# Delta-rule chunk trip: VectorE scales the transposed values and keys earlier in its order

## The chip, the cores and the metric

One core of one Trainium2 chip runs the whole program in one launch. The metric is the device time of an execution in microseconds, taken as the median of several executions. For the kernel before, three executions gave a median of 3739.74 us (3733.02 to 3745.26). One further execution was profiled: it took 3757.32 us, of which 3755.3 us is the span of the trace.

## The reference, cut to what matters

The program is two transformer layers on 8 sequences of 512 tokens with 512 channels. The change lies in the first part, a gated delta-rule attention with 6 heads of 64 channels:

```
for each token t, per head:
    S = S * exp(g_t)
    u = b_t * (v_t - k_t S)
    S = S + k_t^T u
    o_t = (q_t * scale) S
out = (rmsnorm(o) * o_norm_w * silu(gate)) @ Wo
```

A feed-forward block with ternary weights, a rotary attention and a feed-forward block with 4-bit weights follow. They are not touched.

## The kernel before, in words

The delta part works on one sequence per trip, eight trips in all, and cuts a sequence into TT = 4 chunks of 128 tokens. The recurrence inside a chunk is rewritten as a triangular system. Per head it needs a strictly lower block `NL` (decay times key-key products, line 1234), an attention block `AT` (decay times key-query products, line 1239), the values `vn` scaled by the key norm (line 1246) and the keys `kd` scaled by the remaining decay (line 1250). All four are prepared one sequence ahead: while the four chunks of sequence i are run through the recurrence, the same four chunks of sequence i + 1 (`nxt`) get their `NL`, `AT`, `vn` and `kd`. The inverses of the triangular blocks are built between two such chunk stages, together with the projections and convolutions of the next sequence.

Each engine runs its own program in the written order, and a wait holds up everything behind it on that engine. In the chunk stage, for chunk c, the orders are these.

TensorE (lines 863 to 877): `state_products` (L731: keys and queries times the state S, after S and, from the second chunk on, the output `o` of the chunk before are ready), `first_products` (L631, two of the three head pairs), `turn_values` (transposes of the values into PSUM bank 0 and of the keys into bank 1, L647 and L650), `solve` (L742, L745, after the right side `rhs`), `last_products` (L631, the third head pair), `outputs` (L753 the state update, then L757 the output), and `differences` of the next chunk (L623, L624). `differences` writes banks 0 and 1 again, and so it waits until `vn` and `kd` have been read out of them:

```python
                if c >= 1:
                    wait(pe, ev["vn_ready"], i, c)
                    wait(pe, ev["kd_ready"], i, c)
```

ScalarE: `solution` (L975, copies the solved block to SBUF, where `outputs` reads it) and `decays` (L938, the exponential E of the differences, which waits for `AT` of the chunk before, since that reads E).

VectorE (lines 1377 to 1399): `right_side` (L1291 twice, then L1295), `decay_state` (L1298), `lower_blocks` (six L1224 into `NL`; the third pair waits for `last_products`), `new_state` (L1303, after the state update), `output` (L1307, after the output matmuls), in the first chunk `key_decay` (L1217), then `scaled_values` (L1246), `scaled_keys` (L1250), `attention_blocks` (six L1224 into `AT`). Behind these stand fillers: in chunk 0 the residual of the sequence before (L281, from the second trip on), in chunk 1 the layer norm of the sequence after next (L196, while there is one), and in chunks 0 to 2 a row sum (L1143).

GpSimd prepares the decay rows `rg` for the next `differences` (L1063) and squares `o` (L1070).

At the end of the stage TensorE goes on to the transposes of the next layer norm (L219). The second waits for `vn`, the third for `kd`, the fourth for `AT`; then come the rows of the small inverses (L663). Before the first trip, `begin` prepares all four chunks of sequence 0 in a chain of their own.

Of the kernel before, what the change touches and what calls it, by code (L numbers as in the profile page):

```python
# [302 lines left out]
NG = 3  # L303
# [28 lines left out]
def delta_attention(nc, consts, a, load_x, store_x, seqs=SEQS):  # L332
# [12 lines left out]
    with ExitStack() as ctx:  # L345
# [140 lines left out]
        def wait(eng, event, i, k=None):  # L486
            eng.wait_ge(event.sem, event.upto(i, k))

        def at(i, d):

            return i + d if isinstance(i, int) else (i[0], i[1] + d)
# [11 lines left out]
        def by_head(ap):  # L503
            return ap.rearrange("p (h f) -> p h f", f=GD)

        def spread(ap, n=GD):

            return ap.unsqueeze(2).broadcast_to([P, ap.shape[1], n])
# [618 lines left out]
        def _(dve):  # L1127
# [3 lines left out]
            def front(i):  # L1131
                load_wait(i)
                for t in range(TT):
                    ln.take_stats(dve, i, t)
                ln.take_root(dve, i)

            def normalise(i):
                for t in range(TT):
                    ln.apply(dve, i, t)
# [40 lines left out]
            def convolve(i, n, bank):  # L1180
                wait(dve, ev["tap0"], i, n + 1)
                for back in range(1, TAPS):
                    if back > 1:
                        wait(dve, ev["conv"], i, 3 * n + back - 1)
                    ac = acc[:, n % 2, back:T]
                    dve.scalar_tensor_tensor(out=ac, in0=B[bank][:, 0:T - back], scalar=taps[:, n, TAPS - 1 - back:TAPS - back], in1=ac,  # L1186
                                             op0=ALU.mult, op1=ALU.add).then_inc(ev["conv"].sem, 1)
# [27 lines left out]
            def key_decay(i, chain):  # L1215
                wait(dve, ev["ex_ready"], i)
                chain.link(dve.tensor_tensor(kdc[:, :, :], er[:, :, :], cj[:, :, :], ALU.mult))  # L1217
                chain.close()

            def scaled_pair(out, coef, c, u, half):  # L1220
                bank, sl = KQ_AT[u]
                for p in range(2):
                    h = 2 * u + p
                    ins = dve.scalar_tensor_tensor(out=out[:, c * GH + h, :], in0=E[:, p, u, :], scalar=coef[:, c, h:h + 1],  # L1224
                                                   in1=B[bank + p][:, sl.start + half * P:sl.start + (half + 1) * P], op0=ALU.mult, op1=ALU.mult)
                return ins

            def lower_blocks(i, c):
                wait(dve, ev["e_ready"], i, 2 * c + 2)
                wait(dve, ev["kk_ready"], i, 2 * c + 1)  # L1230
                for u in range(NG):
                    if u == NG - 1:
                        wait(dve, ev["kk_ready"], i, 2 * c + 2)
                    ins = scaled_pair(NL, ncj, c, u, 1)
                ins.then_inc(ev["nl_ready"].sem, 1)

            def attention_blocks(i, c):
                for u in range(NG):
# [3 lines left out]
            def scaled_values(i, c):  # L1242
                if c == 0:
                    wait(dve, ev["nk_ready"], i)
                wait(dve, ev["v_turned"], i, c + 1)
                dve.tensor_tensor(by_head(vn[:, c, :]), by_head(B[0][:, 0:GW]), spread(nk[:, c, :]), ALU.mult).then_inc(ev["vn_ready"].sem, 1)  # L1246

            def scaled_keys(i, c):
                wait(dve, ev["k_turned"], i, c + 1)
                dve.tensor_tensor(by_head(kd[:, c, :]), by_head(B[1][:, 0:GW]), spread(kdc[:, c, :]), ALU.mult).then_inc(ev["kd_ready"].sem, 1)  # L1250
# [49 lines left out]
            def new_state(i, c):  # L1300
                wait(dve, ev["ds_done"], i, c + 1)
                wait(dve, ev["t3_ready"], i, c + 1)
                dve.tensor_tensor(S[:, :, :], t3[:, :, :], re_ps[:, 0:GC * GD].rearrange("p (k f) -> p k f", k=GC), ALU.add).then_inc(ev["s_ready"].sem, 1)  # L1303

            def output(i, c):
                wait(dve, ev["os_done"], i, c + 1)
                dve.tensor_tensor(o[:, c, :], t2, qs_ps[:, 0:GW], ALU.add).then_inc(ev["o_ready"].sem, 1)  # L1307

            def begin():
                dve.tensor_copy(X8[:, :, 0:1], eye8[:, 0:1].unsqueeze(1).broadcast_to([P, MATS, 1])).then_inc(preset, 1)  # L1310
                dve.memset(PB[:, :, :, :], 0.0).then_inc(preset, 1)
                front(0)
                normalise(0)
                ln.cut_lo(dve, 0)
                for n in range(NPJ):
                    convolve(0, n, RING[n % 3])
                key_query_norms(0)
                gate_inputs(0)
                chain = log_decay(0)
                coefficients(0, 0, chain)  # L1320
                if seqs > 1:
                    front(1)
                    normalise(1)
                key_decay(0, chain)
                for c in range(TT):
                    lower_blocks(0, c)
                    attention_blocks(0, c)
                    scaled_values(0, c)
                    scaled_keys(0, c)
                dve.wait_ge(preset, 2)  # L1330

            def trip(i, par, first, last, ahead):
                nxt, prv, other = at(i, 1), at(i, -1), 1 - par
                if not first:
                    square_sum(prv, TT - 1)
                    output_scales(prv, other)
                if not last:
                    ln.cut_lo(dve, nxt)
                small_inverses(i)
                if not first:  # L1340
                    scale_output(prv)
                clear_state(i)
                if not last:
                    convolve(nxt, 0, 0)
                if ahead:
                    front(at(i, 2))
                if not last:
                    convolve(nxt, 1, 1)
                    convolve(nxt, 2, 5)
                cut_p(i, 3)  # L1350
                if not first:
                    cut_output(prv)
                merge(i, 3)
                if not last:
                    convolve(nxt, 3, 0)
                cut_p(i, 4)
                if not last:
                    convolve(nxt, 4, 1)
                merge(i, 4)
                if not last:  # L1360
                    convolve(nxt, 5, 5)
                merge(i, 5)
                if not last:
                    gate_inputs(nxt)
                if not first:
                    post_stats(prv)
                if not last:
                    convolve(nxt, 6, 0)
                    chain = log_decay(nxt)
                    convolve(nxt, 7, 1)  # L1370
                    key_query_norms(nxt)
                if not first:
                    post_normalise(prv)
                if not last:
                    convolve(nxt, 8, 5)
                    coefficients(nxt, other, chain)
                for c in range(TT):
                    right_side(i, c, par)
                    if c + 1 < TT:
                        decay_state(i, c, par)  # L1380
                    if not last:
                        if c == 0:
                            wait(dve, ev["p_done"], i)
                        lower_blocks(nxt, c)
                    if c + 1 < TT:
                        new_state(i, c)
                    output(i, c)
                    if not last:
                        if c == 0:
                            key_decay(nxt, chain)  # L1390
                        scaled_values(nxt, c)
                        scaled_keys(nxt, c)
                        attention_blocks(nxt, c)
                    if not first and c == 0:
                        post_add(prv)
                    if ahead and c == 1:
                        normalise(at(i, 2))
                    if c + 1 < TT:
                        square_sum(i, c)
                if last:  # L1400
                    square_sum(i, TT - 1)
                    output_scales(i, par)
                    scale_output(i)
                    cut_output(i)
                    post_stats(i)
                    post_normalise(i)
                    post_add(i)
# [1326 lines left out]
```

## Time and profile before

| what | us |
|---|---|
| median of three executions | 3739.74 |
| profiled execution | 3757.32 |
| its span | 3755.3 |
| busy TensorE, of the span | 3175.1 (85%) |
| busy VectorE, of the span | 2142.1 (57%) |
| chunk stage of the fourth trip, from its first L1291 to the first of the next stage | 666.00 to about 716 |

The page says how long each engine was busy and, per group of instructions, what ended its idle time. The timeline says the same for single instructions: start, duration, engine, line, output and inputs, and in brackets the idle time before it with what ended it. Consecutive VectorE instructions overlap a little in the record: an instruction with a duration of 0.55 us starts the next about 0.47 us after itself. The stage of the change runs seven times with the next sequence's preparation and once, in the last trip, without.

### The profile page before, as it was taken

To read this page: it belongs to the slowest core of one execution; us is meant where nothing else is said; L and a number is where in the kernel's file an instruction comes from. 1 tells how busy PE (TensorE), PEld (TensorE's weight loads), DVE (VectorE), ACT (ScalarE), POOL (GpSimd) and SP (SyncE) were. 2 spreads that over 40 slices of the span, in tenths; PEclk is the share of its full clock that TensorE was granted. 3 is DMA by queue.
4 is the path that set the end of the run, shared out by engine and by line. 5 is a ranking of instruction groups with operands and counts; after the bars stand their busy time and mean duration, and the time that the engine had idled before them with its cause. 6 is when DMAs were issued, how large, how long until landed. Compare 5 with 4: busy or idle time off the path is not lost. (4 is left out here: it accounts for less than half of the span.)

```text
span 3755.3 us, 70754 instructions
## 1 busy us (share of the span) xinstructions
PE 3175.1 (85%) x28608; PEld 1800.4 (48%) x28608; DVE 2142.1 (57%) x4148; ACT 1131.8 (30%) x2102; POOL 924.2 (25%) x716
## 2 busy tenths in 40 slices
PE   4899989999898629999977787788778679999998
PEld 2566767667677404444433343334333334444443
DVE  5555654755643377888875656666665564322332
ACT  3234233232330134333324233323422332222221
POOL 0121111211211107777750111111011042111111
PEclk9899889899997659999988898889889889999999
DMA  2000110110000060000000000000000050000000
GB/s 84 13 13 2 36 35 2 35 35 2 24 19 8 23 235 1 0 0 0 0 20 1 1 2 1 1 1 1 1 1 1 4 121 27 11 11 11 11 11 23
DMA packets 40853, 78.02 MB, mean 21 GB/s; under 512 B 4104, under 2 KB 8968, under 8 KB 40584
## 3 DMA queue, kind: packets, MB, share of 16 engines
q1 hardware_dynamic: 40584, 74.06, 6.1%
q8 instruction: 215, 3.52, 0.4%
q14 instruction: 54, 0.44, 0.0%
HBM read 57.27 MB, written 16.78 MB: 20 GB/s over the span
## 5 line engine op out<-in xcount | busy, mean ns | idle before, releaser
L2596 DVE SCALAR_TENSOR_TENSOR fp_h<-fp_up,fp_silu 128x512 f32<-128x512 f32 x88 | 60.9, 692 | 396.1 <-issue 196.3
L2210 DVE TENSOR_REDUCE ra_mx<-ra_s 128x1 f32<-128x128 f32 (+3 forms) x512 | 227.1, 485 | 99.4 <-PE ra_s L1959 93.9
L2100 ACT ACTIVATE ra_prob<-ra_t 128x512 f32<-128x512 f32 (+3 forms) x512 | 196.7, 439 | 149.6 <-PE ra_t L1984 145.6
L2552 POOL TENSOR_TENSOR fp_h_lo<-fp_h,fp_h_hi 128x512 f16<-128x512 f32 x88 | 109.3, 1242 | 516.7 <-ACT fp_h_hi L2528 516.7
L1186 DVE SCALAR_TENSOR_TENSOR da_acc<-da_b,da_taps,da_acc 128x511 f32<-128x511 f32 (+2 forms) x216 | 160.4, 745 | 115.6 <-ACT da_acc L905 110.0
L1608 PE MATMUL tf_y<-tf_w,tf_h_hi 128*128 128x512 bf16 x512 | 195.1, 381 | 32.0 <-DVE tf_h_lo L1731 31.9
L1956 PE MATMUL ra_s<-ra_kT,ra_qT 64*128 64x128 f16 (+3 forms) x512 | 92.8, 359 | 137.8 <-DVE ra_mx L2210 127.1
L1686 POOL TENSOR_TENSOR tf_sq<-tf_h 128x512 f32<-128x512 f32 x120 | 178.1, 1484 | 84.4 <-DVE tf_h L1726 83.3
L1629 PE MATMUL tf_z<-tf_xT_hi,tf_w 128*128 128x512 f16 x512 | 195.9, 383 | 1.4 <-DVE tf_xT_lo L231 1.4
L1630 PE MATMUL tf_z<-tf_xT_lo,tf_w 128*128 128x512 f16 x512 | 195.6, 382 | 0.0
L1609 PE MATMUL tf_y<-tf_w,tf_h_lo 128*128 128x512 bf16 x512 | 194.6, 380 | 0.0
L1691 POOL TENSOR_TENSOR tf_total<-tf_total,tf_sq 128x512 f32<-128x512 f32 x120 | 170.2, 1418 | 9.4
L1726 DVE TENSOR_TENSOR tf_h<-tf_relu 128x512 f32<-128x512 f32 x128 | 136.5, 1067 | 52.9 <-ACT tf_relu L1657 49.9
L1657 ACT ACTIVATE tf_relu<-tf_z 128x512 f32<-128x512 f32 x128 | 76.4, 597 | 292.3 <-PE tf_z L1630 276.2
L1997 PE MATMUL ra_at<-ra_prob,ra_val 128*32 128x512 f32 (+3 forms) x1024 | 162.5, 462 | 0.0
L2000 PE MATMUL ra_den<-ra_prob,ra_tally 128*32 128x512 f32 (+3 forms) x1024 | 162.4, 462 | 0.0
L2477 PE MATMUL fp_gate<-fp_xT_hi,fp_w_hi 128*128 128x512 f16 x352 | 135.8, 386 | 22.1 <-ACT fp_silu L2524 19.2
L700 PE MATMUL da_b<-da_X,da_PB 64*64 64x32 f32 x2304 | 154.0, 232 | 0.2
L702 PE MATMUL da_b<-da_PB,da_X 64*64 64x32 f32 x2304 | 153.8, 231 | 0.0
L1915 PE MATMUL ra_t<-rw_w_hi,ra_xT_hi 128*128 128x512 f16 x384 | 145.6, 379 | 1.4 <-DVE ra_xT_lo L231 1.4
L2132 POOL TENSOR_TENSOR ra_prob<-ra_prob,ra_table 128x256 f32<-128x256 f32 x64 | 60.7, 948 | 349.1 <-DVE ra_prob L2185 349.1
L1916 PE MATMUL ra_t<-rw_w_lo,ra_xT_hi 128*128 128x512 f16 x384 | 145.5, 379 | 0.0
(377 smaller groups left out, 8242.2 us busy)
## 6 DMA issues: line engine op xcount, KB each, us to landing
fp_words<-fp_words SPq DMA_DIRECT2D x33, 256.0 KB
da_x_in<-x SPq DMA_DIRECT2D x8, 1024.0 KB, 5.6
da_x_res<-x SPq DMA_DIRECT2D x8, 1024.0 KB, 5.5
mixed<-da_x_res SPq DMA_DIRECT2D x8, 1024.0 KB, 4.3
io_x<-mixed SPq DMA_DIRECT2D x8, 1024.0 KB, 13.3
out<-io_x SPq DMA_DIRECT2D x8, 1024.0 KB, 4.3
fp_scl<-fp_scales SPq DMA_DIRECT2D x33, 128.0 KB
tq_stage<-W_fc_T SPq DMA_DIRECT2D x16, 256.0 KB, 5.5
```

Of the source, the lines that this page charges most:

```text
L700: pe.matmul(bank[r, q * 32:(q + 1) * 32], PB[r, g, q, :], sides(X[:, m:m + 1, :], n, 1)[r, 0], start=True, stop=True)
L1186: dve.scalar_tensor_tensor(out=ac, in0=B[bank][:, 0:T - back], scalar=taps[:, n, TAPS - 1 - back:TAPS - back], in1=ac, op0=ALU.mult, op1=A ...
L1608: pe.matmul(y_ps[t][:, :], hh[:, n % 2, tok], w2[:, n, :], start=(n == 0), stop=False)
L1609: mm = pe.matmul(y_ps[t][:, :], hl[:, n % 2, tok], w2[:, n, :], start=False, stop=(n == HC0 - 1))
L1629: pe.matmul(z_ps[n % 2][:, :], w1[:, k, hid], ln.hi[:, k, :], start=(k == 0), stop=False)
L1630: mm = pe.matmul(z_ps[n % 2][:, :], w1[:, k, hid], ln.lo[:, k, :], start=False, stop=(k == KC - 1))
L1686: pool.tensor_tensor(total[:, :] if n == 0 else sq[:, :], h[:, n % 2, :], h[:, n % 2, :], ALU.mult).then_inc(ev["sq_ready"].sem, 1)
L1691: pool.tensor_tensor(total[:, :], total[:, :], sq[:, :], ALU.add).then_inc(ev["total_ready"].sem, 1)
L1997: pe.matmul(at_ps[a_ * HD:(a_ + 1) * HD, k * P:T], val[:, k, 2 * j + e, :], wedge(j, e, k), start=(k == 0), stop=(k == TT - 1))
L2000: mm = pe.matmul(den_ps[b * HD:(b + 1) * HD, k * P:T], tally[:, g, :], wedge(j, e, k), start=(g == 0 and k == 0), stop=(g == QUADS - 1 and ...
L2100: act.activation(wedge(j, e, k), t_ps[step(j, k, e) % RING][:, k * P:T], ACT.Exp, scale=SCORE_SCALE).then_inc(ev["exp_done"].sem, 1)
L2210: dve.reduce_max(mx[:, j % 2, t, e:e + 1], s_ps[e][:, 0:(t + 1) * P], AX).then_inc(ev["mx_ready"].sem, 1)
```

## The change

`lower_blocks` takes the head pairs it works on. In the chunk stage VectorE now runs the first two pairs, then (in chunk 0) `key_decay`, then `scaled_values`, then the third pair, then `new_state`, `scaled_keys`, `output` and `attention_blocks`. The wait for `rhs_ready` ahead of `scaled_values` is for VectorE's own L1295, which reads the row of `vn` that is overwritten. `begin` calls `lower_blocks` with all three pairs, and there the wait for the second set of products now stands ahead of the first pair.

```diff
-            def lower_blocks(i, c):
+            def lower_blocks(i, c, pairs):
                 wait(dve, ev["e_ready"], i, 2 * c + 2)
-                wait(dve, ev["kk_ready"], i, 2 * c + 1)
-                for u in range(NG):
-                    if u == NG - 1:
-                        wait(dve, ev["kk_ready"], i, 2 * c + 2)
+                wait(dve, ev["kk_ready"], i, 2 * c + (2 if NG - 1 in pairs else 1))
+                for u in pairs:
                     ins = scaled_pair(NL, ncj, c, u, 1)
-                ins.then_inc(ev["nl_ready"].sem, 1)
+                if NG - 1 in pairs:
+                    ins.then_inc(ev["nl_ready"].sem, 1)
...
-                    lower_blocks(0, c)
+                    lower_blocks(0, c, range(NG))
...
-                        lower_blocks(nxt, c)
+                        lower_blocks(nxt, c, range(NG - 1))
+                        if c == 0:
+                            key_decay(nxt, chain)
+                        wait(dve, ev["rhs_ready"], i, c + 1)
+                        scaled_values(nxt, c)
+                        lower_blocks(nxt, c, (NG - 1,))
                     if c + 1 < TT:
                         new_state(i, c)
+                    if not last:
+                        scaled_keys(nxt, c)
                     output(i, c)
                     if not last:
-                        if c == 0:
-                            key_decay(nxt, chain)
-                        scaled_values(nxt, c)
-                        scaled_keys(nxt, c)
                         attention_blocks(nxt, c)
```

## Rows read from the trace of the kernel before

**Rows 1.** The page's first line; windows: length, busy by engine (PE first), clock, DMA.
```profile
span 3755.3 us, 70754 instructions
...
666.00:719.00 53.00, 45.72 (x460) 34.40 (x460) 36.81 (x97) 8.46 (x15) 9.54 (x7) 0.85 0.18 61
1238.00:1300.00 62.00, 36.77 (x264) 33.93 (x264) 20.47 (x39) 3.15 (x6) 12.57 (x9) 0.50 0.09 35
```

**Rows 2.** Line 623 (differences): what ended its engine's idle time (us, times).
```profile
  DVE da_kd L1250: 46.1, 24
```

**Rows 3.** Timeline of VectorE, fourth trip, chunk 1 and the start of chunk 2.
```profile
679.39 0.56 DVE L1291 TENSOR_TENSOR da_decayed<-da_recur,da_eg 128x384 f32<-128x384 f32 x1 [0.68 <-PE da_qs L731]
...
683.66 0.61 DVE L1224 SCALAR_TENSOR_TENSOR da_NL<-da_E,da_ncj,da_b 128x128 f32<-128x128 f32 x2 [1.36 <-PE da_b L631]
...
685.65 0.55 DVE L1307 TENSOR_TENSOR da_o<-da_decayed,da_qs 128x384 f32<-128x384 f32 x1 [1.12 <-PE da_qs L757]
686.12 0.55 DVE L1246 TENSOR_TENSOR da_vn<-da_b,da_nk 128x384 f32<-128x384 f32 x1
...
687.05 1.63 DVE L1224 SCALAR_TENSOR_TENSOR da_AT<-da_E,da_cj,da_b 128x128 f32<-128x128 f32 x6
...
691.58 0.54 DVE L1143 TENSOR_REDUCE da_ms<-da_sq 128x6 f32<-128x384 f32 x1
692.52 0.56 DVE L1291 TENSOR_TENSOR da_decayed<-da_recur,da_eg 128x384 f32<-128x384 f32 x1 [0.40 <-PE da_qs L731]
```

**Rows 4.** Timeline of TensorE in the same chunk: last products, output matmuls, differences.
```profile
682.91 0.70 PE L631 MATMUL da_b<-da_qk 64*128 64x256 f32 x4
...
684.06 1.55 PE L757 MATMUL da_qs<-da_decayed,da_AT 128*128 128x64 f32 x12
687.28 0.32 PE L623 MATMUL da_b<-da_future,const_ident 128*128 128x384 bf16 x1 [1.67 <-DVE da_kd L1250]
```

**Rows 5.** Timeline of VectorE, fourth trip, chunk 0.
```profile
670.51 0.60 DVE L1224 SCALAR_TENSOR_TENSOR da_NL<-da_E,da_ncj,da_b 128x128 f32<-128x128 f32 x2 [1.59 <-PE da_b L631]
...
672.50 0.56 DVE L1307 TENSOR_TENSOR da_o<-da_decayed,da_qs 128x384 f32<-128x384 f32 x1 [1.12 <-PE da_qs L757]
672.97 0.18 DVE L1217 TENSOR_TENSOR da_kdc<-da_er,da_cj 128x24 f32<-128x24 f32 x1
...
674.21 1.63 DVE L1224 SCALAR_TENSOR_TENSOR da_AT<-da_E,da_cj,da_b 128x128 f32<-128x128 f32 x6
...
678.16 0.55 DVE L1143 TENSOR_REDUCE da_ms<-da_sq 128x6 f32<-128x384 f32 x1
```

**Rows 6.** Timeline of VectorE, fourth trip, around chunk 2's end.
```profile
699.84 0.55 DVE L1307 TENSOR_TENSOR da_o<-da_decayed,da_qs 128x384 f32<-128x384 f32 x1 [1.12 <-PE da_qs L757]
...
706.41 0.56 DVE L1291 TENSOR_TENSOR da_decayed<-da_recur,da_eg 128x384 f32<-128x384 f32 x1 [3.08 <-PE da_qs L731]
```

**Rows 7.** Timeline of TensorE, end of the fourth trip: fourth transpose.
```profile
715.26 0.66 PE L219 MATMUL da_b<-const_ident,da_ln_x 128*128 128x128 f32 x4 [0.89 <-DVE da_AT L1224]
```

**Rows 8.** Timeline of VectorE, sixth trip: chunk 2 (full clock), chunk 0 (half clock).
```profile
961.58 0.56 DVE L1291 TENSOR_TENSOR da_decayed<-da_recur,da_eg 128x384 f32<-128x384 f32 x1
...
970.21 0.55 DVE L1307 TENSOR_TENSOR da_o<-da_decayed,da_qs 128x384 f32<-128x384 f32 x1 [2.39 <-PE da_qs L757]
...
995.89 0.55 DVE L1307 TENSOR_TENSOR da_o<-da_decayed,da_qs 128x384 f32<-128x384 f32 x1 [1.12 <-PE da_qs L757]
...
1000.83 0.56 DVE L1291 TENSOR_TENSOR da_decayed<-da_recur,da_eg 128x384 f32<-128x384 f32 x1 [1.45 <-PE da_qs L731]
```

**Rows 9.** Timeline of VectorE, last trip, chunk 1.
```profile
1251.50 0.54 DVE L1291 TENSOR_TENSOR da_decayed<-da_recur,da_eg 128x384 f32<-128x384 f32 x1
...
1260.62 0.56 DVE L1307 TENSOR_TENSOR da_o<-da_decayed,da_qs 128x384 f32<-128x384 f32 x1 [2.39 <-PE da_qs L757]
```

**Rows 10.** Timeline before the first trip: VectorE and TensorE, chunk 0 of sequence 0.
```profile
104.97 1.64 DVE L1224 SCALAR_TENSOR_TENSOR da_NL<-da_E,da_ncj,da_b 128x128 f32<-128x128 f32 x6 [9.04 <-PE da_b L631]
...
102.82 2.42 PE L631 MATMUL da_b<-da_qk 64*128 64x256 f32 x12
```

## The prediction
> **What bounds the kernel now.** I read the page first: a span of 3755.3 us [rows 1], in which no engine is busy all the time, so the stage of the change has to be read by itself. The windows come next. The chunk stage of the fourth trip lasts some 50 us and runs with a granted clock of 0.85, which is a mix of the two levels, 2.4 and 1.2 GHz; TensorE is busy 45.7 of 53 us there and VectorE 36.8 [rows 1]. Neither is full, so the stage is a chain that passes between engines, and the third view, the wait list of line 623, shows where it passes: TensorE stood idle 46.1 us in 24 places until `scaled_keys` (L1250) had read bank 1 [rows 2]. Three of the 24 are in `begin`, 21 in the chunk stages (three handovers in each of seven trips). Last I read one chunk in the two timelines side by side. TensorE ends its output matmuls at 684.06 + 1.55 = 685.61 and starts `differences` at 687.28, 1.67 us later [rows 4]. In between VectorE adds the output (685.65), scales the values (686.12) and then the keys [rows 3]. State products of the next chunk stand behind `differences` on TensorE, and VectorE's next right side waits for them (0.40 us at 692.52) [rows 3]. So today the end of a chunk is: output matmuls, three VectorE instructions, differences, state products, right side. I call the time from L1307 to the next L1291 the handover, and the time from L1291 to L1307 the front half.
>
> **The change, part by part.**
>
> *The front half keeps its length.* `vn` now sits ahead of the third pair of `NL`. That pair sat idle 1.36 us for the last products in chunk 1 and 1.59 us in chunk 0 [rows 3, 5]. `vn` takes 0.55 us alone. In chunk 0 L1217 comes on top with its own completion: L1217, `vn` and `kd` take 674.21 - 672.97 = 1.24 us there, `vn` and `kd` take 687.05 - 686.12 = 0.93 in chunk 1, so L1217 is 0.31. 0.55 to 0.86 us fits into 1.36 to 1.59 us: nothing is paid. The values it reads are transposed ahead of the solve, so its wait is over before the third pair's can be. `kd` now sits between the new state and `output`, where VectorE was idle 1.12 us for the output matmuls [rows 3, 5]; 0.55 us fits. The wait for `rhs_ready` is for an instruction that has four or more others behind it; I cost it at nothing. If both covers were gone it would be 2 x 0.5 x 21 = 21 us. The new state itself stays where it is.
>
> *The handover loses a wait.* With `vn` and `kd` read early, `differences` can start as soon as the output matmuls end: 1.67 us earlier in rows 4. Rows 2 give 1.92 us as the mean of all 24, with the three of `begin` in it, so 1.7 us is the value for a chunk stage. The state products still need `output`, whose 0.55 us is shorter than `differences`, so that wait is hidden. What is late next is either the same TensorE chain, 1.7 us earlier, or VectorE's own work behind `output`:
> - Chunk 0: the handover was 679.39 - 672.50 = 6.89 us [rows 3, 5]. TensorE's path becomes 6.89 - 1.7 = 5.2. VectorE's work ended at 678.16 + 0.55 = 678.71, 6.21 after `output`, and loses the stretch from 672.97 to 674.21, 1.24 us [rows 5]: 4.97. TensorE still decides, gain 1.7 us. Seven trips: 11.9 us.
> - Chunk 1: the handover was 692.52 - 685.65 = 6.87 [rows 3]. TensorE's path becomes 5.17, but VectorE's work ended at 691.58 + 0.54 = 692.12, 6.47 after `output`, and loses only 687.05 - 686.12 = 0.93: 5.54. So VectorE, with its layer norm, becomes the bound; the gain is 1.33 us here and 0.93 where VectorE has no idle time today. I take 1.15 for the six trips that have this filler and 1.7 for the seventh: 8.6 us.
> - Chunk 2: 706.41 - 699.84 = 6.57, with VectorE idle 3.08 us at the end of it [rows 6]. Nothing on VectorE is in the way: gain 1.7, seven times, 11.9 us.
>
> *The end of the stage.* The fourth transpose of the next layer norm waits 0.89 us for `AT` [rows 7], and the rows of the small inverses come behind it. `AT` moves up by the 0.93 us that `vn` and `kd` took [rows 3]. The earlier transposes no longer wait for `vn` and `kd`, so the fourth starts with `AT`: 7 x 0.9 = 6.3 us.
>
> *The preparation of sequence 0.* `begin` now waits for all products ahead of the first pair. The first pair started at 104.97, while the twelve matmul records end at 102.82 + 2.42 = 105.24 [rows 10], 0.27 us later, and a little for the signal. The bounds are nothing (if the exponential is later) and the whole of the last products, 0.70 us [rows 4], each four times. I take 0.4 x 4 = 1.6 us lost, as the nearest row has it.
>
> *Sum.* 11.9 + 8.6 + 11.9 + 6.3 - 1.6 = 37 us, at the clock of this execution. The profiled execution becomes 3757.3 - 37 = 3720; against the median of 3739.7 the same 37 us (0.5% between the two changes it by 0.2) gives 3702 us. A measurement of this kernel tells about 0.3% from no change, 11 us.
>
> *The clock.* The gain is not paid at a fixed clock. A handover at 2.4 GHz lasts 1000.83 - 995.89 = 4.94 us and one mostly at 1.2 GHz 6.57 [rows 8, 6]; a front half lasts 685.65 - 679.39 = 6.26 us at 2.4 GHz, 970.21 - 961.58 = 8.63 us when partly at 1.2 [rows 3, 8], and 1260.62 - 1251.50 = 9.12 us in the last trip, whose window has a granted clock of 0.50 with TensorE busy 36.8 of 62 us [rows 9, 1]. So the stage that keeps TensorE busier has the higher clock. The change closes one pause of 1.7 us per chunk, and where VectorE becomes the bound it opens a smaller one ahead of the solve. That can go either way, and both are rivals below. The sum takes the clock as it was.
>
> The Trainium skill, "TensorE: Matmul & The Clock Gate", section "HAM oscillation — how this bites in real kernels", says that pauses between bursts of matmuls bring the engine back to half clock, so that each next burst begins slow. By that rule alone, closing the pauses would give the first rival's 3680 us instead of the sum's 3702. The traces bear it out in part: 0.85 with short pauses against 0.50 with long ones.
>
> **The rivals.**
>
> *The clock rises to 2.4 GHz through the stage.* Then a trip's three chunks take 3 x 6.26 + 4.97 + 5.54 + (4.94 - 1.7) = 32.5 us against 706.41 - 666.00 = 40.4 now [rows 1, 3, 5, 6, 8]: 7.9 us, with the end 8.8, seven times 62, less 1.6: 60 us, 3680 us. For it: idle time of 3 x 1.7 in 40.4 us goes, an eighth. Against it: the front half of rows 8's chunk 0 slowed down at the start of a stage, where no wait for `kd` stands ahead of it.
>
> *The slow stretches move onto the front half.* Today they fall mostly on differences and state products, right behind the pause. If the new pause ahead of the solve draws them onto solve and outputs in the twelve or so handovers where VectorE comes close to being the bound (chunks 0 and 1 of six trips), each costs 8.63 - 6.26 = 2.4 us [rows 3, 8]: 29 us of the 37 go, and 3731 us is left, no change by the measurement.
>
> *Slower: the whole stage falls to half clock.* The mechanism is the same gate, its place all 21 chunks. A front half is then 9.1 us, with the last products doubled 9.8 [rows 9, 4], a handover 2 x 3.24 = 6.5: three chunks 48.9 against 40.4 us, 8.5 worse, 7.6 with the end. On a line between this and the full clock (8.8 better), the change loses from a share of 54% at half clock on, a granted clock of about 0.73, against 0.85 now [rows 1]. At 0.65 it loses 2.7 us a trip: with `begin` 20 us, 3760 us. Against it: more work per microsecond, not less.
>
> *The wait passes on.* `differences` could wait for GpSimd's decay rows or for something else as long as before, or the moved instructions eat their cover; then 3740 us. Against it: those rows are made an entire chunk ahead.
>
> **How the numbers follow.** Forecast 0.62, full clock 0.15, slow stretches on the front half 0.13, slower 0.06, wait passes on 0.04. The forecast's own range is 3690 to 3714. The range for 8 in 10 takes in the full clock below, with a few us for the spread of the executions, and most of the way to the second rival above: 3672 to 3724. Faster by over 0.3%: 0.62 + 0.15 + about half of the second rival's 0.13 = 0.83; within 0.3%: the other half and the last rival, 0.11; slower: 0.06.
>
> **What would show it.** In the changed kernel, L1246 stands in front of the third `NL` pair and L1250 right before L1307, both without moving L1307 against its L1291 (6.26 us at full clock). L623 has no wait left for L1250 in the chunk stages (46.1 us shrinks to the three of `begin`). Handovers shorten to about 5.0 to 5.2, 5.5 and 3.2 to 4.9 us; behind chunk 1 L1291 follows the row sum with no idle time. The fourth transpose no longer waits for L1224. I am wrong if L1307 moves back, if L623 waits for another thing, or if the granted clock of the stage leaves 0.80 to 0.90.

## The result, and the profile of the changed kernel

Over 22 executions of each kernel the changed one has a median of 3736.1 us against 3753.7: ratio 0.9949, 95% interval 0.9933 to 0.9965. So it is faster by 0.35% to 0.67%, some 19 us, where 37 were forecast. The three executions shown ahead of the prediction were quick ones; 3753.7 is the better figure for the kernel before, so of the 34 us between the forecast 3702 and 3736.1 some 14 us are that base and the other 20 are the change. The profiled execution of the changed kernel took 3736.9 us.

The page's first line, then the wait list of line 623 (what ended its engine's idle time, us and times); they are to be read against rows 1 and 2:

```profile
span 3734.9 us, 70767 instructions
```

```profile
  DVE da_kd L1249: 10.8, 3
```

The wait for the keys (L1249 now) is gone from all 21 handovers; only the three of the preparation of sequence 0 are left. The span is 20.4 us shorter. Next, the fourth trip on VectorE, chunk 0 and chunk 1, against rows 3 and 5 (start, duration, engine, line, idle time in brackets; the lines of rows 3 have moved up by one, L1224 has not):

```profile
663.22 0.56 DVE L1290 TENSOR_TENSOR da_decayed<-da_recur,da_eg 128x384 f32<-128x384 f32 x1
...
666.35 0.56 DVE L1245 TENSOR_TENSOR da_vn<-da_b,da_nk 128x384 f32<-128x384 f32 x1
667.55 0.61 DVE L1224 SCALAR_TENSOR_TENSOR da_NL<-da_E,da_ncj,da_b 128x128 f32<-128x128 f32 x2 [0.65 <-PE da_b L631]
...
668.34 0.55 DVE L1249 TENSOR_TENSOR da_kd<-da_b,da_kdc 128x384 f32<-128x384 f32 x1
669.47 0.56 DVE L1306 TENSOR_TENSOR da_o<-da_decayed,da_qs 128x384 f32<-128x384 f32 x1 [0.58 <-PE da_qs L757]
669.94 1.63 DVE L1224 SCALAR_TENSOR_TENSOR da_AT<-da_E,da_cj,da_b 128x128 f32<-128x128 f32 x6
671.49 3.46 DVE L281 TENSOR_TENSOR da_x_res<-da_x_res,da_ln_x 128x512 f32<-128x512 f32 x4
674.88 0.54 DVE L1143 TENSOR_REDUCE da_ms<-da_sq 128x6 f32<-128x384 f32 x1
675.34 0.54 DVE L1290 TENSOR_TENSOR da_decayed<-da_recur,da_eg 128x384 f32<-128x384 f32 x1
...
681.45 0.61 DVE L1224 SCALAR_TENSOR_TENSOR da_NL<-da_E,da_ncj,da_b 128x128 f32<-128x128 f32 x2 [2.74 <-PE da_b L631]
...
684.96 0.55 DVE L1306 TENSOR_TENSOR da_o<-da_decayed,da_qs 128x384 f32<-128x384 f32 x1 [1.92 <-PE da_qs L757]
```

The moved instructions fit into their cover: 0.65 and 0.58 us of idle time are left beside them, and the front half of chunk 0 is 669.47 - 663.22 = 6.25 us (672.50 - 666.00 = 6.50 before). The handover is 675.34 - 669.47 = 5.87 us (6.89 before), and VectorE has no idle time in it: its fillers are the bound. But the front half of chunk 1 is now 684.96 - 675.34 = 9.62 us, where it was 6.26 [rows 3]. TensorE's timeline of the same stretch says why:

```profile
667.88 1.55 PE L757 MATMUL da_qs<-da_decayed,da_AT 128*128 128x64 f32 x12
669.27 0.33 PE L623 MATMUL da_b<-da_future,const_ident 128*128 128x384 bf16 x1
...
674.25 0.49 PE L650 MATMUL da_b<-const_ident,da_qk 128*128 128x128 f32 x3
677.19 1.51 PE L742 MATMUL da_recur<-da_rhs,da_X 64*64 64x64 f32 x12 [2.45 <-DVE da_rhs L1294]
678.63 1.54 PE L745 MATMUL da_recur<-da_rhs,da_XO 128*64 128x64 f32 x12
680.10 1.23 PE L631 MATMUL da_b<-da_qk 64*128 64x256 f32 x4
...
682.10 2.82 PE L757 MATMUL da_qs<-da_decayed,da_AT 128*128 128x64 f32 x12
```

```profile
677.00:687.00 10.00, 9.81 (x57) 8.01 (x58) 5.18 (x18) 0.49 (x1) 0.83 (x1) 0.50 0.50 168
```

The differences start on the heels of the output matmuls, TensorE runs through its work, and then waits 2.45 us for VectorE's right side. Behind that pause the output matmuls take 2.82 us instead of 1.55 and the last products 1.23 instead of 0.70 [rows 4]. The last three figures of the window are the granted clock, the DMA share and GB/s: the clock is 0.50, the 1.2 GHz level. Read from the granted clock of the trace, it fell 0.45 us ahead of the solve, in the pause.

Before the change the slow stretch lay elsewhere. These are the handover of chunk 0 and the front half of chunk 1, in the kernel before and then in the changed one:

```profile
672.50:679.39 6.89, 4.96 (x32) 3.12 (x34) 6.09 (x16) 2.26 (x3) 2.48 (x2) 0.75 0.04 14
679.39:685.65 6.26, 6.02 (x66) 4.74 (x64) 3.75 (x12) 0.49 (x1) 0.18 (x1) 1.00 0.65 194
```

```profile
669.47:675.34 5.87, 4.85 (x44) 3.27 (x42) 5.87 (x13) 2.15 (x3) 2.29 (x2) 1.00 0.02 4
675.34:684.96 9.62, 7.77 (x53) 6.79 (x54) 4.76 (x15) 0.49 (x1) 0.00 (x0) 0.57 0.63 218
```

The DMA share in the front half is much the same, 0.65 and 0.63; the clock is not. Over the seven trips the time at half clock fell from 68.0 to 28.6 us in the 21 handovers and rose from 33.5 to 76.1 us in the 28 front halves. The sum is nearly the same, 101.5 and 104.7 us: the slow stretches have moved, they have not grown.

Summed over the seven trips from the starts of L1291 and L1307 (28 of each; L1290 and L1306 after):

| | before | after | difference |
|---|---|---|---|
| start of the first chunk stage | 219.4 | 228.6 | +9.2 |
| handovers, 21 | 137.1 | 103.1 | -34.0 |
| front halves, 28 | 184.3 | 203.5 | +19.2 |
| rest of the trips, 7 (from the last L1307 to the next trip's L1291) | 697.6 | 684.4 | -13.2 |
| sum, start of the last trip | 1238.4 | 1219.6 | -18.8 |

The wait list of the solve (L742) has the pause as a sum, of the kernel before and then of the changed one:

```profile
  DVE da_rhs L1295: 22.4, 26
```

```profile
  DVE da_rhs L1294: 42.7, 29
```

The handovers gave in sum what was forecast, and TensorE's wait for the right side nearly doubled. More than half of it (19.2 of 34.0 us) was given back in the front halves.

### The profile page after: what moved, and what is told of

Its sections match the earlier page's. It is cut to its first block and busy times, and to the rows that moved or that the text cites. A ratio compares the mean times of both kernels' runs of the same rounds, so it can differ in the third digit from the quotient of the medians.

```text
span 3734.9 us, 70767 instructions
## 1 busy us (share of the span) xinstructions
PE 3167.3 (85%) x28567; PEld 1806.9 (48%) x28608; DVE 2143.6 (57%) x4148; ACT 1130.3 (30%) x2102; POOL 920.4 (25%) x716
## 5 line engine op out<-in xcount | busy, mean ns | idle before, releaser
L1611 PE MATMUL tf_y<-tf_w,tf_h_lo 128*128 128x512 bf16 x512 | 194.5, 380 | 12.8 <-DVE tf_h_lo L1733 11.5
L1610 PE MATMUL tf_y<-tf_w,tf_h_hi 128*128 128x512 bf16 x472 | 179.7, 381 | 23.9 <-DVE tf_h_lo L1733 23.8
```

What stands on the lines that cost most here:

```text
L1610: pe.matmul(y_ps[t][:, :], hh[:, n % 2, tok], w2[:, n, :], start=(n == 0), stop=False)
L1611: mm = pe.matmul(y_ps[t][:, :], hl[:, n % 2, tok], w2[:, n, :], start=False, stop=(n == HC0 - 1))
```

## The experiments

Theory A: with the wait gone, VectorE's fillers bound the first two handovers; TensorE then pauses ahead of the solve, and the front half behind the pause runs at 1.2 GHz. Rival B: the half clock comes with the front half's own small matmuls. Rival C: VectorE has too much work for shorter handovers, whatever their order. All sums below are made as in the table above, from one profiled execution of each kernel.

**Fillers spread (e1).** On top of the change:

```diff
+                fill = [] if first else [lambda t=t: post_add_one(prv, t) for t in range(TT)]
+                if ahead:
+                    fill += [lambda t=t: ln.apply(dve, at(i, 2), t) for t in range(TT)]
...
                         scaled_values(nxt, c)
+                        filler()
                         lower_blocks(nxt, c, (NG - 1,))
...
                         scaled_keys(nxt, c)
+                        filler()
                     output(i, c)
...
-                    if not first and c == 0:
-                        post_add(prv)
-                    if ahead and c == 1:
-                        normalise(at(i, 2))
+                    if c < TT - 1:
+                        filler()
```

`filler` takes the next of the four adds and four scalings; in the last trip, which has no free places, two run behind each output.

> The changed kernel, with VectorE's fillers (four residual adds, four layer norm scalings) no longer in one block behind the attention blocks of chunk 0 and chunk 1 but one at a time: behind the values, behind the keys and behind the attention blocks of chunks 0 to 2. Theory A (with the wait for the keys gone VectorE's block of fillers is the bound of the first two handovers; TensorE then pauses 2.45 and 1.45 us ahead of the solve, and the front half behind such a pause runs at half clock): handovers of chunk 0 and 1 fall from 5.9 and 5.5 us to 3.2 to 3.8, the pause goes, and the front halves of chunks 1 and 2 come back from 9.6 and 8.4 us to 6.3 to 6.6. Some 40 to 60 us less than the changed kernel: ratio to the kernel before 0.980 to 0.985. Rival B (half clock comes with the sparse small matmuls of the front half, whatever stands ahead of it): handovers fall, front halves of two chunks in three stay at 8 to 9.6 us: ratio 0.990 to 0.993. Rival C (VectorE's total work is the bound): handovers stay above 5 us, ratio 0.994 to 0.997.

Measured: ratio 0.9808, interval 0.9785 to 0.9831, median 3684 us. Handovers 77.7 us (103.1 after), front halves 181.3 (203.5). The fourth trip on VectorE, on TensorE, and the stage's window:

```profile
640.47 1.66 DVE L281 TENSOR_TENSOR da_x_res<-da_x_res,da_ln_x 128x512 f32<-128x512 f32 x1
642.05 0.54 DVE L1143 TENSOR_REDUCE da_ms<-da_sq 128x6 f32<-128x384 f32 x1
642.51 0.54 DVE L1295 TENSOR_TENSOR da_decayed<-da_recur,da_eg 128x384 f32<-128x384 f32 x1
...
648.75 0.56 DVE L1311 TENSOR_TENSOR da_o<-da_decayed,da_qs 128x384 f32<-128x384 f32 x1
```

```profile
644.37 0.88 PE L742 MATMUL da_recur<-da_rhs,da_X 64*64 64x64 f32 x12 [0.64 <-DVE da_rhs L1299]
```

```profile
632.00:667.00 35.00, 32.84 (x332) 25.55 (x331) 31.58 (x83) 5.93 (x11) 5.42 (x5) 0.97 0.27 92
```

The pause is 0.64 us instead of 2.45, the front half of chunk 1 is 648.75 - 642.51 = 6.24 us instead of 9.62, and the stage has a granted clock of 0.97; over the same stretch, from the first right side to the last output, it was 0.83 before and 0.81 after. Rival C falls: the same VectorE work fits, once it is in places where VectorE waits anyway. Theory A gave the ratio.

**Extra matmuls in the pause (e2).** Theory A said more: that the pause makes the half clock, not VectorE's order. So, on top of the change, work that nobody needs:

```diff
                         turn_values(nxt, c, 1 - par)
+                        for _ in range((0, 16, 8, 0)[c]):
+                            pe.matmul(B[4][:, 2 * P:4 * P], w_hi[:, 0, 0:P], w_hi[:, 0, 0:2 * P], start=True, stop=True)
                     solve(i, c)
```

> The changed kernel with matmuls added on TensorE between the transposes and the solve of chunks 1 and 2 (16 and 8 of 128x128 by 256, fp16, into half of PSUM bank 4 that nobody reads): pure extra work in the pause ahead of the solve, 0.1 us each at full clock. Theory A: the pause is filled, the front halves of chunks 1 and 2 come back from 9.6 and 8.4 us to 6.3 to 7, handovers of chunk 0 and 1 stay at 5.9 and 5.5 us (VectorE): some 25 us less than the changed kernel, ratio to the kernel before 0.986 to 0.990. Rival B (half clock comes with the front half itself): front halves stay at 8 to 9.6 us or grow by the added work; ratio 0.995 to 1.000.

Measured: ratio 0.9918, interval 0.9898 to 0.9939, between the two theories' ranges and nearer to A's; front halves 184.6 us (203.5), chunk 1 alone 47.8 (60.4). The fourth trip, chunk 1 on TensorE:

```profile
666.20 1.91 PE L873 MATMUL da_b<-da_w_hi 128*128 128x256 f16 x16
668.84 0.88 PE L742 MATMUL da_recur<-da_rhs,da_X 64*64 64x64 f32 x12 [0.73 <-DVE da_rhs L1296]
```

```profile
667.00:677.00 10.00, 9.27 (x101) 7.24 (x98) 8.40 (x23) 1.43 (x3) 2.30 (x2) 1.00 0.61 212
```

The stretch that ran at 0.50 runs at 1.00, with nothing changed but added work ahead of it; the solve's matmuls take 0.88 us again. Rival B falls. Not all front halves came back (chunk 1 of the first two trips is 8.3 and 7.7 us), and the rest of the trips was 699.8 us in the profiled execution, 15 more than after, with 124.8 us at half clock in it against 90.0. The timed gain over the changed kernel (0.9918 against 0.9949) is some 0.3%, 12 us and not the 25 expected, with intervals that overlap a little.

**GpSimd's rows later (e3).** The four adds took 3.46 us where they took 2.49 before, and that lengthens the pause. GpSimd makes the next decay rows as soon as the differences are done; those have moved up, and so its instruction now runs beside the adds:

```profile
671.13 1.47 POOL L1063 TENSOR_TENSOR da_rg<-da_mats,da_g 128x768 f32<-128x768 f32 x1 [0.20 <-PE da_b L624]
```

```diff
                     if not last and c + 1 < TT:
+                        if c == 1 and not first:
+                            wait(pool, post.x_done, prv)
                         decay_rows(nxt, c + 1)
```

> The changed kernel, GpSimd waiting until the residual adds of chunk 0 are done before it makes the decay rows for chunk 2 (from the second trip on). If the four adds of L281 last 3.46 us instead of 2.49 because GpSimd's L1063 now runs beside them: they come back to 2.49 us in all trips, and the handover of chunk 0 falls from 5.87 to 4.9 us, as the prediction had it. If they are long for another reason they stay at 3.46. The front half of chunk 1 (9.62 us) shows whether a pause shorter by 1 us (1.5 instead of 2.45) still ends in half clock.

Measured in one profiled execution: the adds last 2.49 us in all trips, the handover of chunk 0 is 4.89 us, near the prediction's 4.97, in five of the six trips that have the adds (5.96 in the other).

```profile
665.10 2.49 DVE L281 TENSOR_TENSOR da_x_res<-da_x_res,da_ln_x 128x512 f32<-128x512 f32 x4
...
669.04 0.56 DVE L1292 TENSOR_TENSOR da_decayed<-da_recur,da_eg 128x384 f32<-128x384 f32 x1 [0.99 <-PE da_qs L731]
```

So the 0.97 us are contention with GpSimd. The front half of chunk 1 sums to 51.9 us (60.4 after, 43.8 before); behind the four pauses of about 1.5 us it was 9.25, 8.43, 6.31 and 7.98 us. A pause shorter by a microsecond ends in half clock less often, not never.

**The start, undone (e4).** The old waits in `begin`, everything else as in the changed kernel:

```diff
-                    lower_blocks(0, c, range(NG))
+                    lower_blocks(0, c, range(NG - 1))
+                    lower_blocks(0, c, (NG - 1,))
```

> The changed kernel with the old waits in the preparation of sequence 0 (the first two pairs wait for the first products only). From the first differences to the first small inverse step it was 41.0 us before and 45.2 after. If the wait is what costs there: back to 41 to 42.5 us, with the first L1224 5.4 us after the first differences (6.0 after). If most of it is clock: the first L1224 is 0.6 us earlier per chunk, but the stretch stays above 43 us.

Measured, in one profiled execution: from the first differences (L623) to the first step of the small inverses on VectorE (L1253) 38.3 us, below both readings: less than before the change (41.0) and than after it (45.2). The four `NL` blocks of sequence 0, of this kernel and then of the changed one:

```profile
104.24 1.64 DVE L1224 SCALAR_TENSOR_TENSOR da_NL<-da_E,da_ncj,da_b 128x128 f32<-128x128 f32 x6 [8.85 <-PE da_b L631]
...
111.46 1.64 DVE L1224 SCALAR_TENSOR_TENSOR da_NL<-da_E,da_ncj,da_b 128x128 f32<-128x128 f32 x6 [3.10 <-PE da_b L631]
...
118.68 1.64 DVE L1224 SCALAR_TENSOR_TENSOR da_NL<-da_E,da_ncj,da_b 128x128 f32<-128x128 f32 x6 [3.10 <-PE da_b L631]
...
127.30 1.64 DVE L1224 SCALAR_TENSOR_TENSOR da_NL<-da_E,da_ncj,da_b 128x128 f32<-128x128 f32 x6 [4.50 <-PE da_b L631]
```

```profile
107.38 1.64 DVE L1224 SCALAR_TENSOR_TENSOR da_NL<-da_E,da_ncj,da_b 128x128 f32<-128x128 f32 x6 [9.62 <-PE da_b L631]
...
117.60 1.64 DVE L1224 SCALAR_TENSOR_TENSOR da_NL<-da_E,da_ncj,da_b 128x128 f32<-128x128 f32 x6 [6.10 <-PE da_b L631]
...
127.83 1.64 DVE L1224 SCALAR_TENSOR_TENSOR da_NL<-da_E,da_ncj,da_b 128x128 f32<-128x128 f32 x6 [6.11 <-PE da_b L631]
...
138.06 1.64 DVE L1224 SCALAR_TENSOR_TENSOR da_NL<-da_E,da_ncj,da_b 128x128 f32<-128x128 f32 x6 [6.11 <-PE da_b L631]
```

A chunk of that chain takes 7.2 us for two of its three steps here, 10.2 after, 8.5 to 9.8 before. Four more kernels with the new wait had 41.3, 44.8, 45.4 and 44.9 us for the stretch (e1, e2, e3, e8), three more with the old waits 41.1, 38.4 and 38.3 (e5 to e7): all five with the new wait lie above all five without, by 44.3 - 39.4 = 4.9 us in the mean, though the nearest two, e1 and e5, are 0.2 us apart. The kernels with the new wait lose more than its own length, up to 3 us a chunk where 0.4 were expected. Most of that is time at half clock: 25.8 us of the stretch after the change, 18.7 before, 11.5 here (granted clock 0.71, 0.77 and 0.85). With half of that time taken off, 32.2, 31.6 and 32.6 us are left, and 31.6 to 33.8 in all ten kernels. No run tests the clock there alone.

The chunk stages of this kernel are those of the changed one, and they repeat what it showed: chunk 1's front half is 9.62 us in the same four trips.

**The kernel before with spread fillers (e5).** Order of values and keys as before; a filler ahead of the third pair, ahead of the output and behind `AT`.

```diff
                     if u == NG - 1:
+                        between()
                         wait(dve, ev["kk_ready"], i, 2 * c + 2)
...
-                        lower_blocks(nxt, c)
+                        lower_blocks(nxt, c, filler)
                     if c + 1 < TT:
                         new_state(i, c)
+                    if not last:
+                        filler()
                     output(i, c)
...
```

> The kernel before, with its order of values and keys untouched, and only VectorE's fillers taken out of their blocks: one add or one layer norm scaling at a time, ahead of the third pair, ahead of the output and behind the attention blocks. It tells what the fillers are worth without the change. If the two gains simply add, this kernel gains what lay between the changed kernel and the one with spread fillers, ratio 0.985 to 0.988. Theory A says less: TensorE still pauses 1.7 us for the keys in every handover, so handovers stay at 4.9 (full clock) to 6.6 us (half clock) and the front halves at 6.3 to 8.5: ratio 0.990 to 0.998.

Measured: ratio 0.9961, interval 0.9946 to 0.9975. Handovers 133.1 us (137.1 before), front halves 176.9 (184.3). The wait list of L623 there:

```profile
  DVE da_kd L1256: 45.8, 24
```

So the two edits do not add, they need each other. Spreading alone gains 0.4%, since the wait for the keys stays; moving alone 0.5%, since the fillers bind; both together 1.9%.

**All fillers in free places (e6), and with extra matmuls (e7).** e6 is e1 without the filler behind `AT`, so that the eight fall into the places behind the values and the keys of four chunks, and it has the split `begin` of e4; e7 adds ten matmuls ahead of the first solve of a trip. The edit of e6 against e1, without `begin`:

```diff
-                    if c < TT - 1:
-                        filler()
-                        if last:
-                            filler()
+                    if last and c < TT - 1:
+                        filler()
+                        filler()
```

> The changed kernel with each of the eight fillers in a place where VectorE waits for TensorE anyway (behind the values and behind the keys of chunks 0 to 3, none in a handover), and with the old waits in the preparation of sequence 0. Theory A: handovers of all three chunks become 3.1 us at full clock (3.8 to 4.1 with the last fillers in them), front halves 6.3 but for the first one of a trip; against the spread version some 8 us from the handovers and 4 to 6 from the start: ratio to the kernel before 0.976 to 0.979. Rival: a filler of 0.7 us no longer fits into 0.6 us of idle time and pushes the output back, front halves 6.4 to 6.6 in all chunks: ratio 0.980 to 0.983.

> As the one before, with ten matmuls (128x128 by 256, fp16, into a half bank that nobody reads) ahead of the solve of chunk 0, where TensorE still waits 1.3 us for VectorE's right side. Theory A: the first front half, 8.5 to 9.6 us in some trips, becomes 6.3 to 6.6 in all: up to 6 us less than without. Rival: the half clock there was earned ahead of the stage and comes anyway; the added work costs 0 to 5 us.

Measured: e6 0.9807 (0.9783 to 0.9832), e7 0.9796 (0.9767 to 0.9824), medians 3677 and 3673 us. In both no filler is left in a handover of the seven trips: every one lasts 3.1 us, 65 us in all; front halves 176.1 and 180.2. The window of the fourth trip's stage in e6:

```profile
621.18:656.79 35.61, 33.40 (x333) 26.02 (x331) 30.31 (x84) 5.93 (x11) 5.42 (x5) 0.95 0.18 61
```

The ratio is no better than e1's, although 12 us of handovers went. In the profiled execution of e6 they came back in the rest of the trips, 693.5 us against 674.5 in e1: two of its seven are 105.5 and 108.7 us where the others of full length are 97 to 102. The ratio lies in the rival's range, but what the rival names is small: only chunk 1's front halves are 6.5 us, some 2 us in all. e7's first front halves are 7.6 us in four trips, not 6.3: its rival had it right, the extra matmuls bring nothing there.

**Only the keys moved (e8).** The values behind the output again:

```diff
                         lower_blocks(nxt, c, range(NG - 1))
                         if c == 0:
                             key_decay(nxt, chain)
-                        wait(dve, ev["rhs_ready"], i, c + 1)
-                        scaled_values(nxt, c)
                         lower_blocks(nxt, c, (NG - 1,))
...
                     output(i, c)
                     if not last:
+                        scaled_values(nxt, c)
                         attention_blocks(nxt, c)
```

> The changed kernel with the values put back behind the output, so that only the keys are read early. The differences wait for both, so TensorE's wait comes back shorter, for L1245: about 1.67 - 0.47 = 1.2 us in each handover. Handovers of chunk 2 at full clock 4.9 - 0.5 = 4.4 us (3.1 with both). If the two moves were worth half each, handovers would sum to about 120 us (137 before, 103 with both); theory A leaves the front halves where a pause of 1.2 us puts them, between the 184 us of before and the 203 of after.

Measured in one profiled execution: handovers 117.2 us, between 137.1 and 103.1; at full clock 4.43 us in chunk 2, as expected (4.94 before [rows 8], 3.11 with both moves); front halves 182.0 us, not above the 184 of before. Ahead of the solve TensorE waited 30.3 us for the right side in this kernel, between the 22.4 of before and the 42.7 of after; in the first seven trips none of those pauses is longer than 1.68 us. The length of the pause alone does not decide: behind the four of 1.68 us, in chunk 2, the front halves were 8.17, 7.70, 6.24 and 8.46 us.

## Why the prediction was wrong

- **The handover loses a wait: right in the wait, by luck in the sum.** Rows 2's 46.1 us shrank to the three waits of `begin`. 32.4 us were forecast and 34.0 measured, but by chunk it was 8.9, 10.4 and 14.6 us against 11.9, 8.6 and 11.9, and part of it is clock: the handovers have 39 us less at half clock, which the sum had held as it was.
- **The front half keeps its length: wrong, and this is the step that failed.** Its working was right in what it worked out: `vn` and `kd` fit into their cover, and chunk 0's front half was 6.25 us in the fourth trip. But the sum put the clock's part at nothing, and the second rival, slow stretches on the front half at 0.13 and 29 us, is what happened, at 19.2 us (184.3 to 203.5); e1 and e2, which shorten or fill the pause, bring most of it back. The prediction called the pause that opens ahead of the solve smaller than the one that closes; it was 2.45 us against 1.67. It had stopped at VectorE's floor for chunk 0 and 1, 5.0 and 5.5 us, and had not asked how long TensorE would then be without work. From its own numbers it could have been had: TensorE's path at full clock was 4.94 - 1.7 = 3.2 us, VectorE's 5.0 to 5.5, so the pause is about the difference, 1.8 to 2.3 us. The sign that it named for the clock did not warn: over 53 us from the stage's start the granted clock is 0.84 after the change, against 0.85 in rows 1, since the slow stretches moved inside the stage.
- **Chunk 0's floor: mis-sized.** 4.97 us forecast for VectorE, 5.87 measured, and VectorE, not TensorE, decides; the adds met GpSimd's rows, which moved up with the differences (e3 brought 4.89). The prediction asked what is late next on TensorE, and not what the earlier differences set off on GpSimd. It had looked only at whether the rows come in time.
- **The end of the stage: right.** From the last output to L663 it was 3.67 us in five of seven trips, 2.75 after: 0.92 us, forecast 0.9. The other 7 us of the rest's 13.2 lie elsewhere in the rest, which has 110.8 us at half clock before and 90.0 after, in one profile each; no forecast stood for them.
- **The start: mis-sized.** 1.6 us were forecast, 45.2 - 41.0 = 4.2 measured on the stretch itself, another 3.2 from there to the first stage and 1.8 ahead of it, where the two kernels are alike. The ten kernels above differ by some 5 us on the stretch, most of it time at half clock. Between the stretch and the first stage the changed kernel has 6.8 us at half clock and the kernel before none, which is the size of the 3.2; the 1.8 are not explained by a run.
- **The rule of the clock was applied on one side only.** The Trainium skill, "TensorE: Matmul & The Clock Gate", section "HAM oscillation — how this bites in real kernels", was read as speaking for the change, which closes pauses, though both directions stood among the rivals. What it says of pauses holds for one that a change opens as well, and the trace agrees in that: 2.45 us of pause, then 0.50 granted clock. The pauses that this section of the Trainium skill warns of are longer than 2.45 us; here the measurement decides.

So the wait went as forecast, and about half of the gain was given back because the half clock now lies on the front half. What stays open is the rest of the trips: in the first six of a kernel it swings between 95 and 112 us from kernel to kernel and trip to trip, mostly with the time spent at half clock (0 to 32 us; with half of that taken off, 94 to 100 us are left). No experiment steered that.

## What to carry to other kernels

When a wait goes, work out how long the engine behind it will now be idle at its next wait, not only which engine binds: here a pause of 1.7 us was traded for one of 2.45 us in a worse place, and the half clock that moved there with it took back half the gain. Removing a wait and clearing the engine that binds next belong together: 0.5% and 0.4% alone, 1.9% together. And an instruction that is moved up sets off others on engines that were not on the path; look whom they meet there.

## What the runs showed of the hardware

Four residual adds of 128x512 fp32 on VectorE, both inputs in SBUF, took 2.49 us alone and 3.46 us when a GpSimd multiplication of 1.47 us ran beside them; moving that one (e3) gave 2.49 again, and a single add took 0.68 us in a free place and 1.66 us beside GpSimd (e1). The Trainium skill, "SBUF — State Buffer", section "SBUF: two separate sides", says that GpSimd and a VectorE instruction with two SBUF inputs take a shared port in turn, and that the one that starts first holds it. The runs agree: GpSimd's instruction began at 671.13, ahead of the adds at 671.49, kept its 1.47 us, and VectorE paid. In the kernel before it was the other way round: GpSimd's instruction began at 677.74, after an add had begun at 677.56, and took 1.83 us, while the adds kept their 0.68 each.

Matmuls that nobody needs can shorten a stage: e2 adds 24 of them to the middle chunks of each of seven trips, and the front halves shrink by 19 us in the profile.
